# Graph attention with a residual layer norm: TensorE's program without loops, one weight per row, ScalarE normalising the rows

**Trace summary.** One profiled execution on the slowest core, in us unless ns is written; L12 is line 12 of the kernel. 1 busy time (PEld: TensorE's weight loads), 2 busy tenths in 40 slices (PEclk: granted clock), 3 DMA queues, 4 the chain that ended last, 5 costly groups with the idle time before them and its releaser, 6 DMA issues. The chain is left out here.

```text
span 2637.7 us, 88246 instructions
## 1 busy us (share of the span) xinstructions
PE 2460.6 (93%) x39896; PEld 2313.8 (88%) x39896; DVE 2304.5 (87%) x2225; ACT 2177.1 (83%) x2611; POOL 2.9 (0%) x18
## 2 busy tenths in 40 slices
PE   5899899999999999989999989999899999999997
PEld 2444599999999999989999989999899999999997
DVE  5576799898899898898899898998998899989887
ACT  1288898898888898888889788889889889889885
POOL 0000000000000000000000000000000000000000
PEclk9999999999999999999999989999999999999998
DMA  6678764445655446665456564456564455332210
GB/s 192 190 224 271 255 211 165 169 141 198 230 201 179 159 161 210 212 209 187 140 177 216 175 233 164 139 179 220 173 238 156 146 197 196 130 127 84 90 59 34
DMA packets 261105, 463.93 MB, mean 176 GB/s; under 512 B 14664, under 2 KB 186696, under 8 KB 242248
## 3 DMA queue, kind: packets, MB, share of 16 engines
q1 hardware_dynamic: 260688, 457.55, 51.1%
HBM read 387.71 MB, written 69.80 MB: 173 GB/s over the span
## 5 line engine op out<-in xcount | busy, mean ns | idle before, releaser
L1098 PE MATMUL ps<-shared 128*128 128x130 f16 x36864 | 2167.6, 222 | 119.0 <-issue 79.4
L1098 PEld LDWEIGHTS ps<-shared 128*128 128x128 fp8e4 x36864 | 2143.9, 98 | 125.8 <-issue 125.6
L478 ACT ACTIVATE shared<-s1b,n 128x1024 int8<-128x1024 f32 x864 | 916.6, 1137 | 23.0 <-PE ps L1098 23.0
L478 ACT ACTIVATE shared<-z,n 128x1024 int8<-128x1024 f32 x864 | 915.2, 1137 | 18.3 <-PE ps L1098 18.3
L745 DVE TENSOR_TENSOR shared<-shared,adjt 128x2048 int32<-128x2048 int32 x288 | 658.8, 2287 | 155.9 <-ACT shared L478 155.5
L753 DVE TENSOR_TENSOR shared<-shared,adjt 128x2048 int32<-128x2048 int32 x288 | 657.9, 2284 | 0.0
L733 DVE TENSOR_SCALAR shared<-s1b,sc 128x1024 int8<-128x1024 f32 x288 | 203.1, 747 | 51.1 <-PE ps L1098 51.1
L474 ACT CAST z<-ps 128x512 int32<-128x512 f32 x120 | 69.7, 581 | 204.8 <-PE ps L1006 204.7
L733 DVE TENSOR_SCALAR shared<-z,sc 128x1024 int8<-128x1024 f32 x288 | 203.0, 747 | 0.0
L641 DVE TENSOR_SCALAR adj_f<-adj_in 128x2048 uint8<-128x2048 int32 x144 | 175.7, 1220 | 13.6 <-PE ps L1006 12.8
L1070 PE MATMUL ps<-shared 128*128 128x512 f32 x384 | 168.8, 596 | 0.0
(11 more groups left out here) (104 smaller groups left out, 639.0 us busy)
## 6 DMA issues: line engine op xcount, KB each, us to landing
shared<-v_scratch SPq DMA_DIRECT2D x144, 1040.0 KB, 7.7
adj_in<-in_adj_dram SPq DMA_DIRECT2D x144, 1024.0 KB, 7.7
adjt_scratch<-z SPq DMA_DIRECT2D x120, 256.0 KB, 6.9
adjt<-adjt_scratch SPq DMA_DIRECT2D x30, 1024.0 KB, 9.1
v_scratch<-z SPq DMA_DIRECT2D x12, 1040.0 KB, 6.2
z<-in_x_dram SPq DMA_DIRECT2D x48, 256.0 KB, 3.0
s1b<-negs_scratch SPq DMA_DIRECT2D x24, 512.0 KB, 6.5
z<-negs_scratch SPq DMA_DIRECT2D x24, 512.0 KB, 7.8
```

The costliest lines, as they stand in the source:

```text
L478: return act.activation(cmp_i8[s % 3][:, c * IB:(c + 1) * IB], s1b[n % 2], ACT.Sign, bias=n2[:, h, s * SEG + c:s * SEG + c + 1])
L1098: return pe.matmul(ps[:, r // PER_BANK, at:at + REG], m[:, c * IB + t * P:c * IB + (t + 1) * P], V[hp][:, s * SEG + c, sg], start=first, s ...
```

**Starting point.**

| | before |
|---|---|
| median of 3 runs (lowest, highest) | 2634.32 us (2628.94, 2643.45) |
| the profiled execution's own time | 2639.51 us |
| its span | 2637.7 us |
| busy TensorE / VectorE / ScalarE | 2460.6 (93%) / 2304.5 (87%) / 2177.1 (83%) us |
| granted TensorE clock, mean | 0.975 |
| idle of TensorE before the matmuls with the masks (L1098) | 119.0 us, of it 79.4 by issue |
| HBM traffic | 387.71 MB read, 69.80 MB written |

**Task.**

```python
# x (6144, 512) f32; adj (6144, 6144) int32; W (8, 512, 64); a1, a2 (8, 64)
h = jnp.einsum('ni,hif->hnf', x, W)
s1 = jnp.einsum('hnf,hf->hn', h, a1)
s2 = jnp.einsum('hnf,hf->hn', h, a2)
scores = jax.nn.leaky_relu(s1[:, :, None] + s2[:, None, :], negative_slope=0.2)
scores = jnp.where(adj[None] > 0, scores, -9e15)
att = jax.nn.softmax(scores, axis=-1)
out = jnp.einsum('hnm,hmf->hnf', att, h)            # 8 heads of 64, side by side: 512
y = x + jax.nn.elu(out)
return (y - mean(y)) / jnp.sqrt(var(y) + 1e-5)      # over the 512 columns
```

**Change tried.** TensorE's loops over blocks and pairs of heads are written out as 48 heads with constants in their waits; the increments of `passed_pe` are gone. The row factors were `exp(min(0.8u, 0))` for the positive sums and `exp(min(-0.8u, 0))` for the negative ones, and VectorE multiplied both sums; now the negative sums alone are multiplied, by their ratio `exp(-0.8u)`, and the positive ones stay as they are (the quotient is the same). The check on the denominators compares with a table of `exp(-min(0.8u, 0))` in place of a constant, and a check on the least `u` is new. In the first five blocks VectorE normalised the eight row tiles in head 1 (three in segment 1, five in segment 2); now VectorE makes `rstd` and `shift` in segment 1, and ScalarE normalises four tiles in segment 2 and four in segment 3. In the last block the tiles are divided as before.

```diff
-            def head(b, h2, hp, produce):
-                n = b * NH + h2 * 2 + hp
+            def head(n):
+                hp = n % 2
                 for s in range(NSEG):
                     q = n * NSEG + s
                     pe.wait_ge(pos_done, q + 1)
                     if s % 2 == 0:
-                        pe.wait_ge(v_loaded[hp][s // 2], (b * (NH // 2) + h2) * 16 + 16)
+                        pe.wait_ge(v_loaded[hp][s // 2], n // 2 * 16 + 16)
                     if s == 0:
                         pe.wait_ge(evac_a, n + 1)
-                    pe.sem_inc(passed_pe, 1)
...
-            with pe.Fori(0, NB - 1) as b:
-                with pe.Fori(0, NH // 2) as h2:
-                    for hp in range(2):
-                        head(b, h2, hp, True)
-            with pe.Fori(0, NH // 2) as h2:
-                for hp in range(2):
-                    head(NB - 1, h2, hp, False)
+            for n in range(NHEADS):
+                head(n)
...
-            act.activation(ac[:, :, 0, :], t2, ACT.Exp).then_inc(tab_act, 1)
-            act.activation(ac[:, :, 1, :], t3, ACT.Exp).then_inc(tab_act, 1)
+            act.activation(ac[:, :, 0, :], t2, ACT.Exp, scale=-1.0).then_inc(tab_act, 1)
+            act.activation(ac[:, :, 1, :], u, ACT.Exp, scale=SLOPE - 1.0).then_inc(tab_act, 1)
...
             def weigh(n, part=0, t0=0, t1=IBT):
...
-                dve.tensor_tensor(r4, r4, fac, ALU.mult).then_inc(scaled, 1)
+                dve.tensor_tensor(r4[:, :, 1], r4[:, :, 1], ratio, ALU.mult).then_inc(scaled, 1)
                 dve.wait_ge(scaled, n + part + 1)
                 dve.tensor_tensor(num[:, t0:t1], r4[:, :, 0], r4[:, :, 1], ALU.add).then_inc(added, 1)
...
-                dve.tensor_scalar(okt[:, h, b * IBT + t0:b * IBT + t1], num[:, t0:t1, D], VSCALE * LEAST, None,
-                                  ALU.is_ge).then_inc(ok_made, 1)
+                dve.tensor_tensor(okt[:, h, b * IBT + t0:b * IBT + t1], num[:, t0:t1, D],
+                                  ac[:, h, 0, b * IBT + t0:b * IBT + t1], ALU.is_ge).then_inc(ok_made, 1)
...
+            # ScalarE
                     if h == 1 and s == 0 and b:
                         root(b - 1)
+                    if h == 1 and s in (2, 3) and b:
+                        normalise(b - 1, 0, range(4 * s - 8, 4 * s - 4))
...
+            # VectorE
                     if h == 1 and b:
                         if s == 1:
-                            normalise(b - 1, range(0, 3))
-                        if s == 2:
-                            normalise(b - 1, range(3, IBT))
+                            shifts(b - 1)
```

More of the change, by code:

```diff
@@ L25 @@
 BYTE = (2.0 ** 6, 2.0 ** 14, 2.0 ** 22, 2.0 ** 29)
-ROW_SCALE = (0.5, 8.0)
+ROW_LEAST = (VSCALE * LEAST / 0.5, VSCALE * LEAST / 8.0)
+U_LEAST = -60.0
 ACT_TILES = (0, 1, 2, 3, 4, 5)
@@ L168, in bass_gat @@
         wn = sb("wn", [P, 1], F32)
-        judged = sb("judged", [P, 8], F32)
+        judged = sb("judged", [P, 10], F32)
         bad = sb("bad", [P, 1], F32)
@@ L254, in bass_gat @@
         flag_set = sem("flag_set")
-        passed_pe = sem("passed_pe")
         g_first_out = sem("g_first_out")
@@ L417, in _ @@
                         for t in range(IBT):
-                            sp.wait_ge(y_normed, (b - 1) * IBT + t + 1)
+                            sp.wait_ge(y_normed_act, (b - 1) * IBT + t + 1)
                             sp.dma_start(out_r[(b - 1) * IBT + t], y[:, t]).then_inc(out_stored, 16)
@@ L421, in _ @@
                         load_y(b)
-            by_act = by_dve = 0
+            by_act, by_dve = NT - IBT, 0
             for k in range(2):
@@ L429, in _ @@
                         by_dve += 1
-                        sp.wait_ge(y_normed, NT - IBT + by_dve)
+                        sp.wait_ge(y_normed, by_dve)
                     sp.dma_start(out_r[NT - IBT + t], y[:, t]).then_inc(out_stored, 16)
@@ L500, in _ @@
             act.activation(bd[:, 1], t1, ACT.Exp, scale=SLOPE).then_inc(tab_act, 1)
-            act.wait_ge(tab_dve, 3)
-            act.activation(ac[:, :, 0, :], t2, ACT.Exp).then_inc(tab_act, 1)
-            act.activation(ac[:, :, 1, :], t3, ACT.Exp).then_inc(tab_act, 1)
+            act.wait_ge(tab_dve, 2)
+            act.activation(ac[:, :, 0, :], t2, ACT.Exp, scale=-1.0).then_inc(tab_act, 1)
+            act.activation(ac[:, :, 1, :], u, ACT.Exp, scale=SLOPE - 1.0).then_inc(tab_act, 1)
             act.wait_ge(bd_ready, 2)
@@ L566, in root, with normalise @@
                 act.activation(std[:, tiles], mvs[:, tiles, 1], ACT.Sqrt, bias=epsc[:, 0:1]).then_inc(y_std, 1)
-            def normalise(part, tiles):
-                act.wait_ge(y_shift, part + 1)
+            def normalise(b, part, tiles):
+                act.wait_ge(y_shift, b + part + 1)
                 for t in tiles:
@@ L605, in _ @@
                 root(NB - 1, k, HALVES[k])
-                normalise(k, LAST_ACT[k])
+                normalise(NB - 1, k, LAST_ACT[k])
             def path():
@@ L668, in _ @@
                     dve.wait_ge(pool_made, 12)
-                    dve.tensor_reduce(rs[:, :], r32[:, :], AX.X, ALU.max).then_inc(wn_step, 1)
+                    dve.tensor_reduce(rs[:, :], r32[:, :], AX.X, ALU.min).then_inc(wn_step, 1)
             read_scores(1)
@@ L682, in _ @@
             dve.tensor_scalar(t2, u, 1.0 - SLOPE, 0.0, ALU.mult, ALU.min).then_inc(tab_dve, 1)
-            dve.tensor_scalar(t3, u, SLOPE - 1.0, 0.0, ALU.mult, ALU.min).then_inc(tab_dve, 1)
+            dve.tensor_reduce(judged[:, 5:6], u_, AX.X, ALU.min).then_inc(judge_step, 1)
             for s in range(2):
@@ L697, in _ @@
             dve.wait_ge(wn_step, 2)
-            dve.tensor_scalar(ac[:, :, :, :], ac[:, :, :, :], rs[:, 0:1], None, ALU.mult).then_inc(ac_ready, 1)
+            dve.tensor_scalar(ac[:, :, 0, :], ac[:, :, 0, :], rs[:, 0:1], None, ALU.mult).then_inc(ac_ready, 1)
+            dve.wait_ge(judge_step, 1)
+            dve.tensor_scalar(judged[:, 4:5], judged[:, 5:6], U_LEAST, None, ALU.is_ge).then_inc(judge_step, 1)
             dve.wait_ge(bd_ready, 6)
@@ L793, in weigh @@
                 r4 = raw[:, 2 * t0:2 * t1].rearrange("p (t s) f -> p t s f", s=2)
-                fac = ac[:, h, :, b * IBT + t0:b * IBT + t1].rearrange("p s t -> p t s").unsqueeze(3).to_broadcast(
-                    [P, t1 - t0, 2, D1])
+                ratio = ac[:, h, 1, b * IBT + t0:b * IBT + t1].unsqueeze(2).to_broadcast([P, t1 - t0, D1])
                 dve.wait_ge(evac_a, n + 2)
@@ L832, in statistics, with shifts @@
                     dve.bn_aggr(mvs[:, t], stats[:, t]).then_inc(y_aggr, 1)
[L834 to L841, removed]
+            def shifts(b, part=0, t0=0, t1=IBT):
+                dve.wait_ge(y_std, b + part + 1)
+                dve.reciprocal(rstd[:, t0:t1], std[:, t0:t1]).then_inc(y_rstd, 1)
+                dve.wait_ge(y_rstd, b + part + 1)
+                dve.scalar_tensor_tensor(shift[:, t0:t1], mvs[:, t0:t1, 0], -1.0, rstd[:, t0:t1], ALU.mult, ALU.mult
+                                         ).then_inc(y_shift, 1)
             def judge_early():
@@ L847, in judge_early @@
                 dve.tensor_reduce(judged[:, 1:2], okt[:, NH - 1, 0:NT - IBT], AX.X, ALU.min).then_inc(judge_step, 1)
[L848 to L852, removed]
+                dve.tensor_reduce(judged[:, 6:7], xn[:, :], AX.X, ALU.max).then_inc(judge_step, 1)
+                dve.wait_ge(judge_step, 5)
+                dve.tensor_tensor(judged[:, 7:8], judged[:, 6:7], wn[:, :], ALU.mult).then_inc(judge_step, 1)
+                dve.wait_ge(judge_step, 6)
+                dve.tensor_scalar(judged[:, 2:3], judged[:, 7:8], H_SQUARED_MAX, None, ALU.is_lt
                                   ).then_inc(judge_step, 1)
@@ L887, in _, with normalise @@
                         if s == 1:
-                            normalise(b - 1, range(0, 3))
-                        if s == 2:
-                            normalise(b - 1, range(3, IBT))
+                            shifts(b - 1)
             n = NHEADS - 1
             cut = [HALVES[k].start for k in range(2)] + [IBT]
[L894 to L901, removed]
+            def normalise(tiles):
+                for t in tiles:
                     dve.tensor_scalar(y[:, t, :], y[:, t, :], mvs[:, t, 0:1], rstd[:, t:t + 1],
@@ L907, in judge @@
                 dve.tensor_reduce(judged[:, 3:4], okt[:, NH - 1, NT - IBT:NT], AX.X, ALU.min).then_inc(judge_step, 1)
[L908 to L911, removed]
+                dve.wait_ge(judge_step, 8)
+                dve.tensor_reduce(judged[:, 8:9], judged[:, 0:5], AX.X, ALU.min).then_inc(judge_step, 1)
+                dve.wait_ge(judge_step, 9)
+                dve.tensor_scalar(bad[:, :], judged[:, 8:9], -1.0, 1.0, ALU.mult, ALU.add).then_inc(judge_step, 1)
             join(n, 0)
@@ L921, in _ @@
             add_elu(n, 1, cut[1], cut[2])
-            shifts(0)
+            shifts(NB - 1, 0, cut[0], cut[1])
+            normalise(LAST_DVE[0])
```

(26 more changed lines are left out.)

**After the run.** New time over old: 0.9636, so faster.

| | before | after |
|---|---|---|
| median (lowest, highest) | 2633.73 us (2628.94, 2643.45) | 2538.80 us (2538.04, 2540.63) |
| ratio of the times, 95% interval | | 0.9636 [0.9608, 0.9664] |
| span of the profiled execution | 2637.7 us | 2537.1 us |
| busy TensorE / VectorE / ScalarE | 2460.6 / 2304.5 / 2177.1 us | 2427.0 / 2257.4 / 2206.2 us |
| granted TensorE clock, mean | 0.975 | 0.987 |

The kernel became 3.6% faster. TensorE's matmuls are the same; its busy time fell by 33.6 us, at a higher granted clock, and its idle time before the matmuls with the masks by 65.7 us. One stop of 9.6 us in the 79.4 us by issue stands ahead of the first segment and is no turn of the loop; it is still there after (8.9 us), where the profile puts it down to TensorE's own queue.

What follows compares the result with a forecast made beforehand. TensorE was taken to set the pace in the six blocks of heads, with VectorE close behind. From 2634 us, 130 us for the loop's turns came off and 20 us of returning stops were added: 2524 us, range 2490 to 2572.

Steps and rivals of the forecast that it cites:

- the main term: At each turn of TensorE's two-head loop: a stop of 3.79 us by issue, then a slower segment; written out, no such stop.
- The term for the turns: TensorE's loop: 20 turns in the first five blocks and 4 in the last, at 5.5 us, 130 us saved.
- That is slack rather than path: VectorE: the ratio saves 25 us and the moved row tiles 22 us more, none of it counted as time gained.
- the 20 us for the row tiles and the statistics: Stops of 3 to 5 us a block come back from the statistics and ScalarE's row tiles: 15 to 25 us.
- The strongest way to the other side: Straight code needs the same fetching, none of the 130 us returns, ScalarE's 32 us land on the path: 2666 us; slower 0.03.

**Why the prediction was right, and where its terms were off.**

The forecast was 2524 us, in a range of 2490 to 2572 us, and 2538.8 us was measured. The mechanism of the main term held. That the sum came within 15 us is in part luck: one term was 34 us too large, and a gain of 12 us left out and a loss put 6 us too high made up for half of that.

**The main cause was read rightly.** The prediction said that TensorE stops at each turn of its two-head loop, 3.79 us by issue and then a slower segment, and that the straight program has no such stop. With TensorE's program written out alone the kernel took 2536.48 us, 95.7 us less than the 2632.17 us before; with everything but the writing out it took 2638.95 us, no gain at all. With four heads a turn, which keeps half of the turns and every wait against a register, it took 2589.42 us. The faster time comes from the loop's turns and from nothing else of net worth: the smaller weighting gave 12.0 us and the row tiles on ScalarE cost 14.3 us. The prediction read the stop as the branch and the refilling of the instruction stream. The instruction queue moved about two packets more for each stop, which fits; how much of a stop is the refilling is not shown.

**The term for the turns was too large: 24 x 5.5 us = 130 us were forecast, 95.7 us came.** There were two stops fewer than turns: the second loop, that of the last block, follows the first without a stop (768 matmuls from 2240.56 us run through the border), and nothing comes behind the last pair of heads. That leaves 22 stops of 95.7 / 22 = 4.4 us in place of 5.5. The 5.5 us were read at one stop, 3.79 us and 1.60 us of a slower segment, and that stop was at a border between blocks, where both loops turn: the four stops there took 3.65 to 4.07 us, the other eighteen 3.07 to 3.67 us (3.4 on average). And the sum had added up what stood around the stop, as if TensorE would then run at the pace of its matmuls alone, and it does not quite. From one segment to the same one two heads later the kernel before took 95.4 us (first two rows), and with TensorE's program written out alone it took 90.7 us (last two rows), a gain of 4.7 us:

```profile
878.96 7.50 PE L1098 MATMUL ps<-shared 128*128 128x130 f16 x128 [0.45 <-DVE shared L753]
974.39 7.50 PE L1098 MATMUL ps<-shared 128*128 128x130 f16 x128 [0.46 <-DVE shared L753]
...
770.00 7.49 PE L1095 MATMUL ps<-shared 128*128 128x130 f16 x128 [1.15 <-DVE z L788]
860.71 7.49 PE L1095 MATMUL ps<-shared 128*128 128x130 f16 x128 [0.16 <-issue]
```

A pair of segments with no stop comes every 14.92 us (1009.67 to 1024.59 us), and six of them are 89.5 us; the missing 1.2 us is what a pair of heads still loses elsewhere. At the former turn behind head 1, TensorE now waits 0.9 to 2.0 us for VectorE's join.

**"That is slack rather than path" was wrong for VectorE's smaller weighting.** The prediction counted the 25 us of VectorE's time that the ratio saves as slack. With TensorE's loop kept, the ratio and the row tiles together gave nothing (2638.95 us). Once the stops were gone it was path: the ratio on top of the written-out program took the kernel from 2536.48 to 2524.47 us, 12.0 us, about half of the 25 us. A block then took 369.2 us (711.88 to 1081.11 us) in place of 371.5 us (709.73 to 1081.26 us), and a plain pair of heads 90.2 us (779.42 to 869.59 us) in place of 90.7 us (777.74 to 868.45 us).

**That ScalarE's row tiles would cost part of the gain was right; their move cost more than it brought.** The prediction saw 6.4 us bunched in one head of each block and stops of 3 to 5 us a block from these and the statistics, 15 to 25 us in all. With the tiles back on VectorE the kernel took 2524.47 us, so the move cost 14.3 us, 2.9 us in each of five blocks. Of the eight tiles four stood ahead of each of two groups of comparisons on ScalarE that VectorE needed, the second four behind a table load and an exponential that had been there before: VectorE waited 5.70 us for the second group, and then TensorE up to 2.66 us for VectorE. With the tiles on VectorE its longest such wait was 2.6 us, and TensorE's 1.2 us. The statistics cost nothing new: their stop of 4.11 us at the border from head 0 to head 1 had been there before, at 4.14 us.

So the term for the turns was 34 us too large, and a gain of 12 us was left out; 14 of the 20 us for the row tiles and the statistics came, from the row tiles. With the measured terms the sum is 2634 - 96 - 12 + 14 = 2540 us. That it meets the measured 2538.8 us proves nothing further, since each of the three terms is a difference between two of the measured kernels.

The strongest way to the other side, that straight code needs the same fetches and stops for them, fell. The straight program still has its instructions fetched, 315 packets in place of 362, but in it no idle time by issue before the matmuls with the masks is longer than 0.3 us.

**What to carry to other kernels.**

Where the bounding engine's program is a loop, look at its idle time by issue at the turn, over several turns and not at one. What a straight program gains is the difference of whole periods, and the waits around a stop add up to more: 5.4 us at the stop that was read here, where 4.4 us a stop came. A longer body is the cheap test: with half of the turns the kernel took 42.8 us less, and without any 95.7 us. After the largest stop is gone, work that had been slack can be on the path, as 12.0 us of the smaller weighting were here: sum the engines' loads again at the new pace. An operation moved to an engine with idle time on average can still cost, 14.3 us here, if it is put, in one bunch, ahead of work that the others wait for.

**What had not been expected of the hardware.**

A turn of TensorE's loop with a body of 1536 matmuls with the masks left TensorE 3.1 to 4.1 us without work, and moved about two packets of 16.4 KB more in the instruction queue. The Trainium skill gives about 51 ns for a branch and 108 ns for one with a comparison ("Advanced Engine Details and Errata", Control Flow Timing); the idle time of a turn is some thirty times the longer of the two here.

The granted clock does not go by the length of a stop alone. In the kernel with four heads a turn, a stop of 1.97 us was followed by a segment of 9.10 us (granted clock 0.52 in its first 3.58 us), another of 1.96 us by one of 7.50 us and one of 3.56 us by one of 7.67 us (clock 1.00 in both). The stop of 1.97 us and the equal one, and the first stretch behind each of the three (length, busy, clock, DMA):

```profile
786.42 9.10 PE L1099 MATMUL ps<-shared 128*128 128x130 f16 x128 [1.97 <-DVE z L789]
1166.64 7.50 PE L1099 MATMUL ps<-shared 128*128 128x130 f16 x128 [1.96 <-DVE z L789]
...
786.42:790.00 3.58, 3.58 (x35) 0.52 0.93 365
1068.17:1071.00 2.83, 2.83 (x50) 1.00 0.90 295
1166.64:1170.00 3.36, 3.35 (x59) 1.00 0.99 376
```

What tells them apart was not tried.
